# Counting stage: one-hots of the low digit made by VectorE for every fourth group

**Profile.** One profiled execution on the slowest core, in us unless ns is written; L12 is line 12 of the kernel. 1 busy time (PEld: TensorE's weight loads), 2 busy tenths in 40 slices (PEclk: granted clock), 3 DMA queues, 4 the chain that ended last, 5 costly groups with the idle time before them and its releaser, 6 DMA issues.

```text
span 5604.7 us, 87245 instructions
## 1 busy us (share of the span) xinstructions
PE 4357.9 (78%) x22438; PEld 3508.1 (63%) x22438; DVE 2835.3 (51%) x9111; ACT 1971.7 (35%) x4346; POOL 1722.1 (31%) x1965
## 2 busy tenths in 40 slices
PE   3666798995887889898989894777877557777773
PEld 1111487884666669797979794666666446666663
DVE  5889411225777641414141416666666665555555
ACT  3999522321000033343433341343333213334331
POOL 2435500002777600000000001545455224444541
PEclk7555799997878689999999997666666666666665
DMA  4333344122333503131313131222222212222223
GB/s 121 84 84 89 79 130 135 51 82 66 104 104 104 94 23 118 39 116 37 117 39 116 35 109 42 66 65 68 63 67 67 39 51 65 66 64 65 66 63 46
DMA packets 247210, 425.76 MB, mean 76 GB/s; under 512 B 71984, under 2 KB 179345, under 8 KB 246795
## 3 DMA queue, kind: packets, MB, share of 16 engines
q0 software_dynamic: 82464, 186.42, 14.0%
q1 hardware_dynamic: 153672, 229.56, 12.5%
q10 hardware_dynamic: 10784, 6.46, 0.5%
HBM read 345.07 MB, written 77.19 MB: 75 GB/s over the span
## 4 chain that ended last, share of the span: by engine, by line
PE 43%; issue 14%; DVE 12%; DMA 7%; POOL 6%; SPq 3%; DVEq 2%; ACT 2%; ACTq 1%; POOLq 0%
PE psO L1096 13%; POOL ARENA L171 6%; DMA ARENA<-source_rows,SLOT 6%; PE psO L1091 5%; PE psO L672 5%; PE psE L1055 3%; PE psO L228 2%; PE psE L655 1%; SPq L975 1%; PE psO L1100 1%; DMA adjacency_blocks<-ARENA 1%; PE psE L1066 1%; PE psL L1060 1%; PE psX L1060 1%; SPq L976 1%
## 5 line engine op out<-in xcount | busy, mean ns | idle before, releaser
L171 POOL DMA_INDIRECT ARENA<-source_rows,SLOT x1392 | 1384.6, 995 | 1754.1 <-issue 1015.3
L1096 PE MATMUL psO<-ACCR,AFR 128*128 128x256 f32 x3125 | 764.7, 287 | 0.0
L1129 DVE SCALAR_TENSOR_TENSOR H<-psO,st,H 128x256 f32<-128x256 f32 x175 | 84.6, 484 | 1006.8 <-PE psO L1100 788.9
L1096 PEld LDWEIGHTS psO<-ACCR,AFR 128*128 128x128 f32 x3125 | 587.4, 188 | 4.8 <-issue 1.7
L1091 PE MATMUL psO<-ACC,ARENA 128*128 128x257 f32 (+1 forms) x2500 | 546.3, 381 | 17.5 <-ACT ARENA L1005 17.5
L1005 ACT CAST AFR<-ARENA 128x3200 fp32r<-128x3200 uint16 x125 | 358.2, 2869 | 538.0 <-PE psO L1100 538.0
L1091 PEld LDWEIGHTS psO<-ACC,ARENA 128*128 128x128 f32 x2500 | 475.0, 190 | 87.7 <-ACT ARENA L1005 22.3
L228 PE MATMUL psO<-ARENA,OHW 128*128 128x256 f32 x928 | 350.0, 514 | 170.4 <-DVE ATT L202 169.0
L292 POOL COPY OH<-X 128x256 f32 (+1 forms) x25 | 10.3, 414 | 1473.8 <-DVEq L1684 1447.0
L1096 PE MATMUL psO<-RECR,AFR 128*128 128x256 f32 x1750 | 417.6, 281 | 0.0
L588 DVE SCALAR_TENSOR_TENSOR W1S<-W1S,gs,psO 128x65 f32<-128x65 f32 (+1 forms) x1160 | 310.5, 317 | 197.2 <-PE psO L672 112.4
(11 more groups left out here) (379 smaller groups left out, 7625.0 us busy)
## 6 DMA issues: line engine op xcount, KB each, us to landing
ARENA<-adjacency_blocks SPq DMA_DIRECT2D x150, 800.0 KB, 4.3
adjacency_slots<-ARENA SPq DMA_DIRECT2D x405, 100.0 KB, 1.8
ARENA<-source_rows,SLOT POOLq DMA_INDIRECT x1392, 2.8
ARENA<-adjacency_slots SPq DMA_DIRECT2D x200, 100.0 KB, 1.9
adjacency_blocks<-ARENA SPq DMA_DIRECT2D x25, 800.0 KB, 3.6
source_rows<-ACC SPq DMA_DIRECT2D x10, 642.5 KB
ACC<-edge_pairs POOLq DMA_DIRECT2D x257, 2.0 KB, 1.9
REC<-edge_records POOLq DMA_DIRECT2D x232, 8.0 KB, 2.1
```

What stands on the lines that cost most here:

```text
L171: pool.indirect_dma_start(G[:, s, c, 0:width], None, table[:, :], bass.IndirectOffsetOnAxis(ap=SLOT[:, s, c:c + 1], axis=0))\
L1096: nc.tensor.matmul(psO[:, n % 2, 0:F], AFR[:, n % 2, s, :], rows, start=(s == 0 and part == 0), stop=False)
```

**Old kernel.**

| | before |
|---|---|
| time, median of 3 runs | 5606.98 us (5603.27 to 5607.28) |
| the profiled execution: its own time / its span in the trace | 5606.93 us / 5604.7 us |
| first and last Abs of the counting stage start at | 97.4 us / 608.9 us |
| busy over the span: PE / DVE / ACT / POOL | 4357.9 / 2835.3 / 1971.7 / 1722.1 us |

**Reference program.**

```python
agg = jax.ops.segment_sum(x[src], dst, num_segments=num_nodes)   # first network, twice
...
for l in range(N_LAYERS):                                        # third network, five layers
    ...
    agg = jax.ops.segment_sum(msg, col, num_segments=n)
```

**Patch.** For groups with g % 4 == 3 ScalarE makes nothing. VectorE makes their LOW in `marks`, with one instruction more for each column: the 128-wide ramp plus the (negative) digit, compared with 0. The waits on ScalarE's semaphore `rows_marked` count three groups out of four.

```diff
@@ counts_act
             for g in range(NGA):
                 if g in FIRST:
                     pairs_here(act, FIRST.index(g))
-                since(act, "rows_marked", 2 * g)
+                if g % 4 == 3:
+                    continue
+                since(act, "rows_marked", 2 * (g - g // 4))
                 for c in range(2):
                     last = nc.scalar.activation(APART[:, c, :], IOTA16[:, 0:P], ACT.Abs, bias=PAIR[:, g, c, 0:1])
                 last.then_inc(sem("rows_marked"), 1)
-                act.wait_ge(sem("rows_marked"), 2 * g + 1)
+                act.wait_ge(sem("rows_marked"), 2 * (g - g // 4) + 1)
                 since(act, "counts_done", g - 3)
...
@@ counts_pe
                 pe.wait_ge(sem("pairs_marked"), g + 1)
-                pe.wait_ge(sem("rows_marked"), 2 * g + 2)
+                pe.wait_ge(sem("rows_marked"), 2 * (g + 1 - (g + 1) // 4))
...
@@ counts_dve, marks(g)
                 for c in range(2):
                     last = nc.vector.tensor_scalar(KOH[:, g % 4, c, :], IOTA16[:, 0:AK], PAIR[:, g, c, 1:2], None,
                                                    ALU.is_equal)
+                    if g % 4 == 3:
+                        last = nc.vector.tensor_scalar(LOW[:, g % 4, c, :], IOTA16[:, 0:P], PAIR[:, g, c, 0:1], 0.0,
+                                                       ALU.add, ALU.is_equal)
                 last.then_inc(sem("pairs_marked"), 1)
```

**After the run.** The edit saved 1.5% of the run time.

The changed kernel takes 5519.01 us (median of 4 runs, 5517.6 to 5527.73) against 5607.13 us before (5603.27 to 5610.91): a ratio of 0.9846, 95% interval 0.9829 to 0.9863. It is 88 us faster; 33 us were forecast. The profiled execution took 5518.71 us, with a span of 5516.5 us.

A forecast was written before the change was run, and what follows sets the result against it. The prediction took ScalarE to bound the counting stage at 1.268 us a group and VectorE next at about 1.18 to 1.19 us; 0.08 us less over 404 groups gives 33 us, so 5574 us, range 5558 to 5593 us.

The forecast's parts named there:

- ScalarE bounds the stage: Counting stage: ScalarE makes 355 groups in 450 us, one each 1.268 us, busy 1.203 us of that.
- VectorE would bound it next: Counting stage after the change: ScalarE falls to 0.95 us a group, VectorE sets a period of about 1.18 to 1.19 us.
- VectorE needs 1.13 us a group without the extra work: Counting stage: VectorE's busy time taken as 450 us less 49 us idle, over 355 groups, 1.13 us each.
- The row that was taken as proof that no gap is needed: Counting stage: where a pair of comparisons takes 0.72 us, VectorE's sum starts at its end, so idle time is no fixed cost.
- the two narrow comparisons cost 0.24 us in four groups, 0.06 us a group: VectorE, counting stage: two added 128-wide comparisons per four groups, estimated 0.12 us each (0.09 by width, at most 0.29).
- The prediction's own two readings of VectorE's need: Counting stage: VectorE's busy time a group, 1.13 us from its idle time, 1.11 us by the stretch.
- GpSimd's record loads would slow VectorE: Counting stage: part of the slower case, in which GpSimd's record loads slow VectorE; no separate size given.
- the way to a slower kernel: Counting stage: extra comparisons cost like wide ones, gaps partly stay, record loads slow VectorE; 1.30 us a group, 5620 us; slower 0.07.
- nearly all of the stage's gain reaches the end: After the counting stage: the next stage waits for the last stored group, so nearly all of the 33 us reaches the end.
- nothing else changes: Rest of the kernel: no term given; the forecast gain is the counting stage's 33 us only.

**Why the prediction was right in direction and wrong in size.**

The kernel became 88 us faster where 33 us were forecast. The main cause is the one forecast: ScalarE was the bound of the counting stage, a quarter of its work went to VectorE, which had room, and the stage fell from 513 to 454 us (first Abs to the first matmul behind the stage), 59 us less, 1.12 instead of 1.27 us a group over 404 groups. The second cause was not forecast at all: 26 us from where ScalarE's later code lies.

**That ScalarE bounds the stage and VectorE would bound it next: right.** After the change VectorE is busy 199.86 of 200 us, ScalarE waits for TensorE to free its ring, and the sums of VectorE wait for nothing. With VectorE's extra comparisons left out, VectorE was still busy throughout and the stage became 24 to 27 us shorter: no other engine held the stage at its new pace.

**That VectorE needs 1.13 us a group without the extra work: wrong, the first mis-sized term.** The prediction took 450 us, subtracted the 49 us recorded as idle, and divided by 355 groups. With VectorE's extra comparisons left out, and VectorE still busy throughout, the stage took 427 us in one run, 1.06 us a group: 1.01 us in its quiet part, 1.09 us beside the record loads. The 0.07 us too many are about 28 us over 404 groups, about the whole error in the stage. The reason is that recorded busy time is not the time an engine needs. In the records of this kernel an instruction of VectorE starts about 0.1 us before the end of the one before it, if nothing holds it up. Before the change, the sum had to wait for TensorE behind its comparisons, so this overlap did not take place there, and a recorded idle time of 0.17 us in the quiet part (0.14 us on average) hid a room of about 0.26 us: from sum to sum 1.27 us before, 1.01 us in a plain group after. The rows before already showed the overlap: VectorE's three groups of instructions are busy 429.7 us there and idle 49 us, 479 us in a stretch of 450. The row that was taken as proof that no gap is needed, a sum that starts at 608.22 us, exactly at the end of the 0.72 us comparisons before it, was held by TensorE: in the kernel before, TensorE's product for this sum ended only at 607.35 + 0.83 = 608.18 us, as the profile models its end:

```profile
607.35 0.83 PE L910 MATMUL psO<-H 128*128 128x400 bf16 x2 [0.44 <-DVE H L929]
```

So that row showed a wait just long enough to hide the overlap, not the shortest distance. In the kernel after, a comparison recorded with 0.33 us is followed by the next instruction after 0.23 us (303.42 to 303.65 us). The Trainium skill has this overlap in its page Perfetto Trace Analysis (section Optimizing Scalar/DVE Operations): the latency that the profiler records has a part that overlaps with the next instruction. This trace agrees, with its 0.1 us.

**That the two narrow comparisons cost 0.24 us in four groups, 0.06 us a group: a little low.** In the quiet part a plain group takes 1.01 us and one with them 1.34 us, 0.33 us more, 0.16 for each, where 0.12 was estimated. With them left out, the pace gained 0.08 us a group in the quiet part and 0.05 us beside the record loads, and the whole stage 24 to 27 us, 0.06 to 0.07 us a group. So over the stage this term was about right. (The prediction's own two readings of VectorE's need, 1.11 and 1.13 us, make 1.17 to 1.19 us with it, not 1.18 to 1.19; the stage took 1.12.)

**That GpSimd's record loads would slow VectorE: it fits, but is not shown.** From about 380 us on, where they are issued, a group takes 1.15 instead of 1.09 us, so the average is 1.12 and not 1.09; no run without these loads was made. They were named as part of the way to a slower kernel, which did not come.

**That nearly all of the stage's gain reaches the end: right. That nothing else changes: wrong, the term that was put at nothing.** Of 60 us, 57 are left ahead of the first attention layer and 60 again ahead of the last one, so the stage's gain is kept. The prediction had no term for code that the change does not touch, and gave no reason for that. But the last attention layer, whose code is the same, took 888 instead of 914 us between two fixed points. Before the change ScalarE waited 13 times, 31.7 us in all, at the first instruction of a turn of its loop there, and the instruction queue moved 69 packets between these points; after the change the waits are gone and 4 packets are left, five fewer for each wait. The change had removed 403 instructions of ScalarE ahead of this loop. Two runs show that the position of ScalarE's later code is the reason. With 403 idle semaphore increments put in their place, the changed kernel took 5546.97 us, its counting stage as fast as in the changed kernel and its loop back at 910 us. With 109 such increments ahead of the counting stage of the kernel before, and nothing else changed, that kernel took 5588.27 us (20 us less, interval 15 to 32), its loop 887 us. The prediction looked only at what instructions do and not at where they lie.

**The sum.** 59 us of the stage and 1 us ahead of it, 26 us of the loop and 2 us behind the loop make the 88 us; the changes in between (3 us lost in the first layer that uses the counts, 3 us won in the first attention layer) cancel, and their reasons stay open. Against the forecast of 33 us, the stage gave 26 us more, the loop 26 us that were not forecast, and the rest 3 us. That the two misses point the same way is chance.

**What to carry to other kernels.**

What an engine needs for a cycle is the time from one start to the next in a cycle where nothing waits, not its period less its recorded idle time; where a wait stands in each cycle, the recorded idle time understates the room. If the busy times of an engine's groups and its idle time add up to more than the stretch, its records overlap. A change that adds or removes instructions ahead of a loop moves that loop within the engine's program: before a gain or loss is put down to the change, compare the stages that it does not touch, and the packets of the instruction queue. A loop whose first instruction waits for "issue" in every turn may be cured by shifting it with idle instructions, as in the run that put 109 of them into the kernel before.

**What the runs showed of the hardware that was not expected.**

A loop of 305 instructions on ScalarE cost 22 to 27 us more in 14 turns, 1.6 to 1.9 us a turn, in one position than in another: 910 to 914 us (two kernels) against 887 to 888 us (two kernels), with 176 to 178 packets of instructions over the program against 110 to 112. The first attention layer has a loop of the same 305 instructions at another place and shows no such wait in either kernel. The Trainium skill gives a mechanism in its page Runtime: NRT & Kernel Launch (section Instruction fetch mechanics): most engines hold two blocks of 256 instructions, and a taken branch to a block outside these two waits until it is fetched. The runs agree with it, in that a shift by 109 instructions did what one by -403 did, which is the same place within 256; other block sizes that divide 512 fit as well. That a loop of 305 instructions touches two such blocks in one position and three in another is arithmetic, and which position is which in the loaded program was not seen.
